# Setup merged with the first projections, and the places of the last but one batch computed ahead of the last batch's factors

## What was changed

The separate setup block goes. Its bodies become functions that the first half's projection block calls on each engine ahead of its own work; they are unchanged except where shown. The four norm parameters that the weights need are loaded behind the first quarter of the tokens instead of behind all four, and two products go to other PSUM banks. DVE takes statistics and factors by quarters: columns 0 to 7, then 8 to 15, then 16 to 31 (in the second half 0 to 7, then 8 to 31), between the groups' normalisation and copies, in code without a loop. The clearing of the first queue is issued behind the last tokens' landing. In the routing, the last call of `find_places` for batch 3 moves ahead of `factors` for batch 4.

```diff
-        x_stats, ln_own = sem("x_stats"), sem("ln_own")
+        late_loads = sem("late_loads")
...
-        with nc.Block() as block:
-            @block.sync
-            def _(sp):
-                for i in range(4):
-                    sp.dma_start(X[:, 8 * i:8 * i + 8, :], xv[:, 8 * i:8 * i + 8, :]).then_inc(x_in[i], 16)
-                for i, v in enumerate((ln1_w, ln1_b, ln2_w, ln2_b, at_ln_w, at_ln_b)):
-                    sp.dma_start(lnp[:, i:i + 1], v.rearrange("(p a) -> p a", a=1)).then_inc(loads, 16)
-                sp.wait_ge(loads, 16 * 8)
...
+        def setup_sync(sp):
+            def load_tokens(i):
+                sp.dma_start(X[:, 8 * i:8 * i + 8, :], xv[:, 8 * i:8 * i + 8, :]).then_inc(x_in[i], 16)
+
+            load_tokens(0)
+            for i, v in enumerate((ln1_w, ln1_b, ln2_w, ln2_b)):
+                sp.dma_start(lnp[:, i:i + 1], v.rearrange("(p a) -> p a", a=1)).then_inc(loads, 16)
+            for i in range(1, 4):
+                load_tokens(i)
+            for i, v in enumerate((at_ln_w, at_ln_b)):
+                sp.dma_start(lnp[:, 4 + i:5 + i], v.rearrange("(p a) -> p a", a=1)).then_inc(late_loads, 16)
+
+        def setup_scalar(act):
+            act.dma_start(prodV[0][:, 0:2, :], qkv_w.rearrange("(a p) f -> p a f", p=P)).then_inc(loads, 16)
...
+            act.wait_ge(made_ps, 1)
+            act.activation(made[:, :], banks[2][:, 0:2 * E + 3], ACT.Copy).then_inc(made_ready, 1)
+            act.wait_ge(pair_ps, 1)
+            act.activation(WpL[:, D:HW], banks[3][:, 0:E], ACT.Copy).then_inc(pair_ready, 1)
+
+        def setup_gpsimd(pool):
...
+            pool.wait_ge(loads, 16 * 6)
...
+        def setup_tensor(pe):
+            pe.wait_ge(loads, 16 * 6)
...
+            pe.matmul(banks[2][:, 0:2 * E], average, routes, start=True, stop=True)
...
-            def _(dve):
-
-                for i in range(4):
-                    dve.wait_ge(x_in[i], 16)
-                    for j in range(8 * i, 8 * i + 8):
-                        ins = dve.bn_stats(stats[:, j, :], X[:, j, :])
-                ins.then_inc(x_stats, 1)
-                dve.wait_ge(x_stats, 1)
-                input_norm(dve, ln_own)
...
@@ -401,10 +388,20 @@
             with nc.Block() as block:
                 @block.sync
                 def _(sp):
+                    if half == 0:
+                        setup_sync(sp)
                     for c in credited:
                         sp.sem_inc(c, CREDIT)
                     if half == 0:
+                        sp.wait_ge(consts, 1)
+                        sp.wait_ge(x_in[3], 16)
                         clear_queue(sp, 0)
+                        sp.wait_ge(late_loads, 32)
+
+                if half == 0:
+                    @block.gpsimd
+                    def _(pool):
+                        setup_gpsimd(pool)
 
                 @block.vector
                 def _(dve):
@@ -426,16 +423,40 @@
                         dve.tensor_copy(V1[:, bass.ds(n * 4, 4), :],
                                         pv[u][:, 0:4 * VW].rearrange("p (k f) -> p k f", k=4)).then_inc(v_copied, 1)
 
-                    if half:
-                        input_norm(dve, ln_own)
-
-                    dve.scalar_tensor_tensor(shift[:, :], mean[:, :], -1.0, r0[:, :], ALU.mult, ALU.mult)\
-                       .then_inc(coef, 1)
-                    ahead_of(dve, G, normalise, keep_k, by=2)
+                    chain = Chain(dve, ln_own)
+
+                    def statistics_of(c):
+                        dve.wait_ge(x_in[c], 16)
+                        for j in range(8 * c, 8 * c + 8):
+                            ins = dve.bn_stats(stats[:, j, :], X[:, j, :])
+                        return ins
+
+                    def factors_of(a, b):
+                        norm_factors(chain, a, b, True)
+                        dve.scalar_tensor_tensor(shift[:, a:b], mean[:, a:b], -1.0, r0[:, a:b], ALU.mult, ALU.mult)\
+                           .then_inc(coef, 1)
+
+                    if half == 0:
+                        chain(statistics_of(0))
+                    factors_of(0, 8)
+                    normalise(0, 0)
+                    normalise(1, 1)
+                    if half == 0:
+                        chain(statistics_of(1))
+                    factors_of(8, NT if half else 16)
+                    for n in range(G):
+                        if half == 0 and n < 2:
+                            ins = statistics_of(n + 2)
+                        if half == 0 and n == 1:
+                            chain(ins)
+                            factors_of(16, NT)
+                        if n + 2 < G:
+                            normalise(n + 2, n % 2)
+                        keep_k(n, n % 2)
                     dve.tensor_tensor(rho[:, :], variances[:, 1, :], r01[:, :], ALU.mult).then_inc(coef, 1)
-                    dve.wait_ge(coef, 2)
+                    dve.wait_ge(coef, 4 - half)
                     dve.tensor_tensor(rho[:, :], rho[:, :], r0[:, :], ALU.mult).then_inc(coef, 1)
-                    dve.wait_ge(coef, 3)
+                    dve.wait_ge(coef, 5 - half)
                     dve.wait_ge(v_copied, done(G - 1))
                     dve.tensor_tensor(H2[:, :, D:HW], V1[:, :, VC:VW], bcast(rho[:, :], 2, E), ALU.mult)
 
@@ -460,6 +481,8 @@
                                             WvL[:, :], start=True, stop=True)
                         ins.then_inc(v_ps, 1)
 
+                    if half == 0:
+                        setup_tensor(pe)
                     ahead_of(pe, G, turn, project)
 
                 @block.scalar
@@ -479,8 +502,14 @@
                                        pqk[u][:, 0, :].rearrange("p (s b) -> p s b", s=2), ACT.Identity, bias=bq)\
                            .then_inc(q_copied, 1)
 
-                    act.wait_ge(coef, 1)
-                    ahead_of(act, G, scale, keep_qv)
+                    if half == 0:
+                        setup_scalar(act)
+                    scale(0, 0)
+                    for n in range(G):
+                        if n + 1 < G:
+                            scale(n + 1, (n + 1) % 2)
+                        act.wait_ge(coef, 1 if n < 2 else 2 if half or n < 4 else 3)
+                        keep_qv(n, n % 2)
 
 
 
@@ -633,8 +662,8 @@
                 factors(BATCHES - 2)
                 choose(choice_chain, BATCHES - 2)
                 statistics(BATCHES - 1)
+                find_places(choice_chain, BATCHES - 2)
                 factors(BATCHES - 1)
-                find_places(choice_chain, BATCHES - 2)
                 choose(choice_chain, BATCHES - 1)
                 find_places(choice_chain, BATCHES - 1)
```

More of the change, by code:

```diff
@@ L237, in macaron_kernel @@
         proj_by_r = prodV[1][:, 5, 0:P]
-        with nc.Block() as block:
-            @block.sync
-            def _(sp):
-                for i in range(4):
-                    sp.dma_start(X[:, 8 * i:8 * i + 8, :], xv[:, 8 * i:8 * i + 8, :]).then_inc(x_in[i], 16)
-                for i, v in enumerate((ln1_w, ln1_b, ln2_w, ln2_b, at_ln_w, at_ln_b)):
-                    sp.dma_start(lnp[:, i:i + 1], v.rearrange("(p a) -> p a", a=1)).then_inc(loads, 16)
-                sp.wait_ge(loads, 16 * 8)
[L247 to L258, removed]
-                for r in range(2):
[L260 to L344, removed]
-            def _(dve):
-                for i in range(4):
-                    dve.wait_ge(x_in[i], 16)
-                    for j in range(8 * i, 8 * i + 8):
-                        ins = dve.bn_stats(stats[:, j, :], X[:, j, :])
-                ins.then_inc(x_stats, 1)
-                dve.wait_ge(x_stats, 1)
-                input_norm(dve, ln_own)
@@ new lines, in setup_scalar @@
+        def setup_scalar(act):
+            act.dma_start(prodV[0][:, 0:2, :], qkv_w.rearrange("(a p) f -> p a f", p=P)).then_inc(loads, 16)
+            act.dma_start(proj_in, proj_w).then_inc(proj_loaded, 16)
+            act.dma_start(Wr[:, :], router_w).then_inc(loads, 16)
+            act.wait_ge(proj_loaded, 16)
+            act.activation(proj_by_r.rearrange("f (r g d) -> f r g d", r=2, d=HD),
+                           proj_in.rearrange("f (g r d) -> f r g d", r=2, d=HD), ACT.Copy)\
+                .then_inc(proj_turned, 1)
+            act.wait_ge(wt_ps, 1)
+            src = banks[0][:, 0:2 * P].rearrange("f (g c) -> f g c", c=4 * HD)
+            for r in range(2):
+                act.activation(rawQ[:, r * VC:(r + 1) * VC].rearrange("f (g d) -> f g d", d=HD),
+                               src[:, :, r * HD:(r + 1) * HD], ACT.Copy)
+            for W, c in ((rawK, 2), (rawV, 3)):
+                for r in range(2):
+                    act.activation(W[:, r * VC:(r + 1) * VC].rearrange("f (g d) -> f g d", d=HD),
+                                   src[:, :, c * HD:(c + 1) * HD], ACT.Copy)
+            act.activation(WpL[:, 0:D], banks[0][:, 2 * P:3 * P], ACT.Copy).then_inc(raw_ready, 1)
+            act.wait_ge(made_ps, 1)
```

(67 more changed lines are left out.)

## What the kernel has to compute

```python
x = x + 0.5 * ffn(ln(x), ...)
x = x + attn(ln(x), ...)
x = x + 0.5 * ffn(ln(x), ...)

def ffn(h, ln1_w, ln1_b, ln2_w, ln2_b, qkv_w, proj_w, router_w, w1, w2):
    qkv = ln_wb(h, ln1_w, ln1_b) @ qkv_w.T                  # 16 query heads, 8 key/value heads of 8
    a = softmax(causal(q @ k.T / sqrt(8))) @ v
    y = h + a @ proj_w.T
    z = ln_wb(y, ln2_w, ln2_b)
    probs = softmax(z @ router_w); top 2, renormalised
    # each token goes into the queue of its experts, in order, up to a capacity of 1280
    queue[expert, place] = z[token]
    e = gelu(queue @ w1) @ w2
    return y + scatter_add(prob * e)
```

## The kernel as it stood

| what | us |
|---|---|
| median of three runs | 1125.93 |
| the profiled execution, its time and its span | 1126.66, 1124.9 |
| busy: PE, DVE, POOL, ACT | 840.7, 805.9, 458.7, 402.2 |
| setup block, its last instruction ends | 17.4 |
| first half: last projection copied, routing starts | 47.2, 48.3 |
| second half: norm factors begin | 725.1 |
| second half: batch 3's scatters begin, the last scatter of batch 4 begins | 920.8, 940.0 |
| second half: first matmul of the experts | 944.9 |
| first half: the same three | 210.5, 229.6, 234.4 |
| first half: TensorE turns group 3 | 28.9 |
| second half: DVE idle ahead of the first copy of projected keys | 3.14 |
| two TensorE matmuls of 512 columns, at 21.2 and at 29.4 | 2.05, 1.02 |

### One profiled run, no edit

The page is one execution under the profiler, slowest core; times in us unless marked ns, Lnnn a source line. Parts: engine busy times, 40 slices in busy tenths (PEclk is TensorE's granted clock), DMA queues, the critical chain, the costliest instruction groups (busy, mean ns, idle before and its releaser), DMA issues. The chain is left out here.

```text
span 1124.9 us, 22418 instructions
## 1 busy us (share of the span) xinstructions
PE 840.7 (75%) x6741; PEld 651.2 (58%) x6741; DVE 805.9 (72%) x2443; ACT 402.2 (36%) x766; POOL 458.7 (41%) x507
## 2 busy tenths in 40 slices
PE   4876767269999806589999999597766643999990
PEld 2544436259999703356666666363444442999990
DVE  5699999535556668778888888467999971555564
ACT  2634332212222203425555555473343220222220
POOL 2000768625555571423333333200048663555551
PEclk9888766679999957969999999896978766999996
DMA  7999011023323141622212111000001101323226
GB/s 150 153 248 227 28 34 54 19 61 92 101 66 90 35 149 54 193 64 60 59 57 58 58 58 31 3 0 1 1 20 37 48 14 49 91 81 84 64 72 224
DMA packets 116880, 83.93 MB, mean 75 GB/s; under 512 B 18286, under 2 KB 106070, under 8 KB 115280
## 3 DMA queue, kind: packets, MB, share of 16 engines
q1 hardware_dynamic: 104736, 66.35, 23.6%
q0 software_dynamic: 9216, 12.40, 3.5%
q10 hardware_dynamic: 2864, 4.40, 1.1%
HBM read 42.74 MB, written 46.73 MB: 80 GB/s over the span
## 5 line engine op out<-in xcount | busy, mean ns | idle before, releaser
L733 POOL DMA_INDIRECT queue<-Z,put_at x128 | 168.6, 1317 | 268.6 <-issue 137.5
L987 POOL DMA_INDIRECT answers<-prodQ,answer_at x160 | 155.9, 974 | 168.5 <-DVE prodQ L960 123.0
L919 ACT ACTIVATE prodQ<-pair 128x1024 f32<-128x1024 f32 x80 | 81.9, 1024 | 259.1 <-PE pair L881 259.1
L881 PE MATMUL pair<-prodQ 128*128 128x256 f32 x640 | 155.4, 387 | 2.8 <-ACT prodQ L919 1.6
L1172 DVE TENSOR_REDUCE kT<-bank 128x3 f32<-128x384 f32 x256 | 134.8, 552 | 29.6 <-PE bank L1164 22.7
L891 PE MATMUL bank<-prodQ 128*128 128x128 f32 x1280 | 155.7, 275 | 0.0
L891 PEld LDWEIGHTS bank<-prodQ 128*128 128x128 f32 x1280 | 149.2, 192 | 0.1
L928 DVE TENSOR_SCALAR prodQ<-bank,lnp 128x256 f32<-128x256 f32 x80 | 43.5, 544 | 135.9 <-PE bank L870 135.9
L1406 POOL TENSOR_SCALAR_AFFINE_SELECT prodV<-prodV 128x512 f32<-128x512 f32 x128 | 81.5, 637 | 140.3 <-ACT prodV L1531 140.1
L881 PEld LDWEIGHTS pair<-prodQ 128*128 128x128 f32 x640 | 117.6, 194 | 17.6 <-ACT prodQ L919 2.3
L1531 ACT ACTIVATE prodV<-pair 128x768 f32<-128x768 f32 x128 | 103.5, 811 | 55.8 <-PE pair L1433 55.7
(11 more groups left out here) (211 smaller groups left out, 1687.3 us busy)
## 6 DMA issues: line engine op xcount, KB each, us to landing
queue<-blank SPq DMA_DIRECT2D x2, 5280.0 KB, 36.2
prodQ<-queue SPq DMA_DIRECT2D x80, 132.0 KB, 2.5
answers<-blank SPq DMA_DIRECT2D x2, 4096.0 KB, 29.6
prodQ<-in_L_ffn_moe_w_dram SPq DMA_DIRECT2D x32, 256.0 KB, 3.1
prodQ<-q_parts SPq DMA_DIRECT2D x33, 128.0 KB
V<-answers SPq DMA_DIRECT2D x16, 256.0 KB, 6.8
kT<-answers ACTq DMA_DIRECT2D x16, 256.0 KB, 7.7
q_parts<-kT SPq DMA_DIRECT2D x16, 192.0 KB, 2.2
```

The lines of the kernel that those rows point to most:

```text
L733: pool.indirect_dma_start(queue, bass.IndirectOffsetOnAxis(ap=put_at[:, j, k:k + 1], axis=0), Z2[:, j, :], None, bounds_check=E * CAP - 1, ...
L881: ins = pe.matmul(st_ps[b][:, :, :].rearrange("p a c -> p (a c)")[:, f * CH:(f + 1) * CH], w1s[u][:, f * P:(f + 1) * P], xeT[b], start=Tru ...
L919: act.activation(hidden[q % 2].rearrange("p a b -> p (a b)"), st_ps[q % 2][:, :, :].rearrange("p a c -> p (a c)"), ACT.Gelu).then_inc(h_re ...
L987: pool.indirect_dma_start(answers, bass.IndirectOffsetOnAxis(ap=answer_at[q % NCH][:, a:a + 1], axis=0), ye[q % 2][:, a * D:(a + 1) * D], ...
```

## Expected

DVE was taken as the engine in front of the path in all three places the change touches. From 1125.9 us, -5.0 (tails), -0.6 (second half's projections) and +0.6 (first half) gave 1120.9 us, range 1118.2 to 1123.4.

## Measured

The edit hardly moved the run time (-0.38%).

The changed kernel takes 1119.5 us (median of 20 runs), the kernel before 1124.41 us (20 runs beside it). The ratio is 0.9962, 95% interval 0.9951 to 0.9972: 4.3 us faster, between 3.1 and 5.5 (the two medians alone lie 4.9 apart). The profiled execution took 1118.5 us, with a span of 1115.8; the profiled one of before had 1124.9. That pair is 9.1 us apart, twice the timed difference, so the trace has to be read stretch by stretch.

What follows compares the result with a forecast made beforehand.

Steps and rivals of the forecast that it cites:

- The tails: End of each routing: batch 3's places behind batch 4's statistics start GpSimd's scatters 2.5 us earlier in both halves, -5.0 us.
- The second half's projections: Start of the second half: the norm chain over 8 columns takes about 3.3 us instead of 4.0 over 32, -0.6 us.
- The first half: Start to routing: group 0 projected 6 us earlier, but DVE's three chains eat nearly all of it; -0.5 to +2, taken +0.6.
- The sum of DVE's work: First half: statistics, three chains, normalising and first copies, 28.5 us in all, put group 3's tiles at about 28.7.
- a side risk: First half: a pause of some 3 us ahead of group 3 may leave TensorE at its cold pace, up to +2 us.
- the two setup terms: The second half's projections at -0.6 us and the first half at +0.6 us.
- my zero: The second half's projections, -0.6 us, and the first half, +0.6 us, taken together.
- The strongest way to the other side: First half: late DVE pushes groups 2 to 7 back 6 us or more, TensorE cold, 1127 us; slower given 0.03.

## Review

### Why the prediction was right in its total, and where a step was off

**The main cause: the places of the last but one batch, computed in front of the last batch's factors, start GpSimd's last 16 scatters 2.5 us earlier in each half.** The kernel before with this one call moved took 0.9955 of the time (0.9938 to 0.9972), 5.1 us less; the whole change took 0.9962 (0.9951 to 0.9972), 4.3 us less. The rest of the change adds nothing that shows.

- *The tails, forecast at -5.0 us.* The ranks were there at 916.70 and DVE read them at 919.31, while GpSimd stood idle for 5.51 us and then needed 1.28 us for each of 16 scatters, which the experts wait for. That was read rightly. From the start of the last batch's statistics to the experts' first matmul the changed kernel takes 26.44 and 26.63 us instead of 28.99 and 29.20: -2.55 and -2.57. Nothing gave it back: the last batch's places, at 919.04, were 3.5 us early for their first scatter, at 922.52.
- *The second half's projections, forecast at -0.6 us.* The first chain fell from 4.01 to 3.30 us, and the whole stretch from 33.77 us to 32.71; in five other runs with the changed code it took 32.70 to 32.88, and in the one with the old code and the places moved 33.32. Between -0.4 and -1.1 us, then, around the forecast.
- *The first half, forecast at +0.6 us: this step was mis-sized.* The sum of DVE's work (statistics, three chains of norm factors, normalisation and copies up to group 3) was right in kind and 1 us too long: group 3's tiles turned at 27.75, forecast 28.7, since the chains took 10.4 us instead of 10.6, the normalisation 4.2 instead of 4.6 and the copies 1.0 instead of 1.3. What I had priced as a side risk, up to +2 us, was the term that decides: TensorE has nothing to do ahead of turning group 3, and whether it is at its slow pace behind that pause. In the changed kernel's profiled execution it was not, and the routing started 1.10 us earlier than before; in that of the same kernel with only the places put back it idled for 4.12 us, was granted 0.50, took 1.92 us instead of 1.02 for two matmuls, and the routing started 1.24 us later than before. Timed, the merged setup without the moved places was slower than the kernel before, ratio 1.0017 (1.0005 to 1.0028), +1.9 us, where my sum of the two setup terms said 0. With 32 idle transpositions in the pauses, and the tiles arriving at the very same time, the routing started 2.34 us earlier and the ratio was 0.9999 (0.9986 to 1.0011); with one chain in place of three, and no pause once the first tiles are turned, it was 0.9998 (0.9985 to 1.0011). So the pauses ahead of turning groups 2 and 3 are the likely cause of some 2 us, and without them the merged setup is level with the separate one. What they cost on average is not shown: with the places moved too, three chains and one chain took 0.9962 and 0.9959.
- *Why the total held nonetheless.* 1120.9 us was forecast and 1119.5 measured, but the kernel before was measured again too, at 1124.41 instead of the 1125.93 that I started from. The difference was forecast at 5.0 and is 4.3 us, with the tails full and the setup a little worse than my zero. That the first half's term did little harm was partly luck: +0.6 lay between the two cases that the traces show, -1.1 and +1.2.
- *The strongest way to the other side* was named as groups 2 to 7 pushed back by 6 us with a cold TensorE. Its mechanism appeared; from the fast to the slow case it moved the routing by 2.3 us and not by 6, since TensorE is at full pace again within one group. Only with the weights folded late as well did the routing start 3.8 us later than in the kernel before.
- *The two profiles are 9.1 us apart, and the change only 4.3.* 2.7 us of it lie in the two routings up to the last statistics, where no instruction changed and DVE is busy 144.3 us in both kernels. The kernel before had 0.77 and 0.79 of TensorE's clock there and took 157.13 and 156.92 us, the changed one 0.80 and 0.82 and took 155.84 and 155.54. The kernel with only the places moved had 0.84 in its second one and took 153.14. The profiled execution of before, 1126.66 us, was also one of its slower ones. No run ties these 2.7 us to the change: three runs with the merged setup had 0.79 again, and 156.7 to 156.8 us. The clock also goes with the time among runs of one and the same kernel: of 42 runs of the kernel before, the nine with a mean granted clock of 0.870 or more took 1120.3 to 1122.4 us, the other 33 took 1123.1 to 1126.9. The profiled execution of before had 0.862, that of the changed kernel 0.870.

What stays open: how often the changed kernel meets the slow pace behind the pause ahead of turning group 3. One profile of it shows 47.17, two of kernels with the same three chains 49.51 and (with weights folded late) 52.04. Whether the setup costs anything beside the moved places isn't settled by the times either: 0.9962 against 0.9955, intervals overlapping.

### What to carry to other kernels

Where an engine ends a stage with a row of equal, unhurried issues (16 scatters of 1.28 us), look for what starts the row, not for what is busy: a result that lay ready for 2.6 us behind a chain for the next batch was worth 5 us in one moved line. An early start of the first group was worth nothing by itself (projected at 13.85 or, with one chain, at 20.50, the kernel took 0.9962 and 0.9959); count the producer's whole work up to the group from which the consumer runs without a pause, and look at the pauses left in between, as TensorE can pay for an idle stretch after it has ended (1.92 us instead of 1.02 for two matmuls, behind 4.12 us of idleness). Before a difference of two traces is explained, cut both at the same landmarks and check the stretches in which nothing changed.

### What the runs showed of the hardware that was not expected

- The same pause in the same code ended at either pace. Between the projections of groups 0 and 1 TensorE idled for 2.74 us in the changed kernel and then took 1.91 us for two matmuls (granted 0.50 from 19.6 us on); with only the places put back it idled for 2.95 us and took 1.02 (granted 1.00). The Trainium skill, "TensorE: Matmul & The Clock Gate", Part 1, says that the activity monitor runs freely and does not restart with the kernel, so that the same kernel changes pace at other places from run to run. These two traces agree with that.
- A slow group can be the cheaper one: at half pace group 1 filled the time up to 26.4, so the next pause was 1.31 us and group 2 ran at 1.00; at full pace it ended at 23.6, and behind the pause of 4.12 us the turning of group 3 and the projection of group 2 ran at 0.50.
- The granted clock is given as 1.00 up to the first projection in every trace here (at 13.8 us in the changed kernel, at 21.2 in the one before), though its first two matmuls of 512 columns took 1.92 to 2.05 us, as they do at 0.50 elsewhere (1.91 to 1.92), and not 1.02. At the beginning of these traces the durations show the pace, and not the column.
- The place of four small transfers in the queue moved their neighbours little here: with the norm parameters behind the first quarter of the tokens instead of behind all four, the folding of the weights began 5.2 us earlier (first transposition at 7.02 instead of 12.25 in otherwise the same kernel), and the second quarter of the tokens came 0.6 us later (DVE began on it at 8.13 with one chain of factors in the merged setup, and at 7.49 in the kernel before).
